# A recurrent mixer kernel: opening of the first chunk, last step sizes and the rows of the low step-size product

**Trace summary.** The page is one execution under the profiler, slowest core; times in us unless marked ns, Lnnn a source line. Parts: engine busy times, 40 slices in busy tenths (PEclk is TensorE's granted clock), DMA queues, the critical chain, the costliest instruction groups (busy, mean ns, idle before and its releaser), DMA issues.

```text
span 2741.1 us, 41647 instructions
## 1 busy us (share of the span) xinstructions
PE 2650.1 (97%) x14980; PEld 1529.4 (56%) x14980; DVE 2393.4 (87%) x2900; ACT 1584.7 (58%) x2657; POOL 1999.0 (73%) x957
## 2 busy tenths in 40 slices
PE   6999999899999999999999999989999998999999
PEld 3545555355555555555555555556666665565644
DVE  5978887699999998888888888899999999999920
ACT  4445535666666667777777777755555555444500
POOL 2302223188899898989898988989899898999811
PEclk9999999999999999999999999999999998999999
DMA  7755476244555545454454546565654657666541
GB/s 247 236 177 192 143 261 212 102 164 149 179 174 179 182 129 160 128 157 135 140 153 139 155 124 171 177 187 133 164 145 134 166 132 242 180 180 186 157 126 58
DMA packets 338798, 449.10 MB, mean 164 GB/s; under 512 B 170592, under 2 KB 181088, under 8 KB 334496
## 3 DMA queue, kind: packets, MB, share of 16 engines
q1 hardware_dynamic: 338592, 446.43, 54.5%
HBM read 312.39 MB, written 133.96 MB: 163 GB/s over the span
## 4 chain that ended last, share of the span: by engine, by line
PE 36%; DVE 29%; issue 10%; POOL 2%; DMA 1%; SPq 1%; ACT 0%; DVEq 0%; POOLq 0%; ACTq 0%
DVE inj L1555 16%; DVE ysum L1575 9%; PE main_bank L1794 7%; PE main_bank L1796 7%; PE xtp_turned L1752 6%; PE main_bank L1870 4%; PE misc_bank L1796 4%; PE misc_bank L1794 4%; PE misc_bank L1870 2%; POOL inj L1699 1%; DVE work L1609 1%; DMA gs_s<-work 1%; PE main_bank L1805 1%; DVE us L1584 1%; DVE xa L1620 1%
## 5 line engine op out<-in xcount | busy, mean ns | idle before, releaser
L1699 POOL TENSOR_TENSOR inj<-dd,bb 128x2048 f32<-128x2048 f32 x255 | 1156.8, 4537 | 170.1 <-PE xtp_turned L1752 169.2
L1752 PE MATMUL xtp_turned<-ident,inj 128*128 128x128 f32 x4096 | 626.3, 276 | 39.8 <-DVE inj L1555 30.5
L1555 DVE TENSOR_TENSOR_SCAN inj<-ssm_decay,carry,inj 128x512 f32<-128x512 f32 x512 | 651.7, 1273 | 2.8 <-ACT ssm_decay L1405 2.2
L1555 DVE TENSOR_TENSOR_SCAN inj<-main_decay,carry,inj 128x512 f32<-128x512 f32 x512 | 648.3, 1266 | 1.5 <-ACT main_decay L1405 1.3
L1752 PEld LDWEIGHTS xtp_turned<-ident,inj 128*128 128x128 f32 x4096 | 504.1, 142 | 253.1 <-DVE inj L1555 79.1
L1575 DVE SCALAR_TENSOR_TENSOR ysum<-xtp_turned,cT,ysum 128x512 f32<-128x512 f32 x707 | 517.1, 732 | 94.8 <-PE xtp_turned L1752 94.0
L1405 ACT ACTIVATE main_decay<-dd,aneg 128x512 f32<-128x512 f32 x511 | 351.4, 688 | 386.4 <-DVE inj L1555 386.0
L1405 ACT ACTIVATE ssm_decay<-dd,aneg 128x512 f32<-128x512 f32 x511 | 352.5, 690 | 302.7 <-DVE inj L1555 301.6
L1794 PE MATMUL main_bank<-xx,work 128*128 128x512 f16 x936 | 354.8, 379 | 0.2 <-ACT work L1418 0.2
L1796 PE MATMUL main_bank<-xx,work 128*128 128x512 f16 x936 | 354.8, 379 | 0.0
L1712 POOL TENSOR_TENSOR ysum<-ysum,work 128x512 f32<-128x512 f32 x239 | 305.8, 1280 | 10.5 <-ACT work L1451 10.5
(11 more groups left out here) (210 smaller groups left out, 3953.1 us busy)
## 6 DMA issues: line engine op xcount, KB each, us to landing
bb<-bt_s SPq DMA_DIRECT2D x128, 512.0 KB, 6.0
work<-w_s SPq DMA_DIRECT2D x48, 512.0 KB, 3.9
work<-in_gu_q SPq DMA_DIRECT2D x88, 256.0 KB, 3.4
u_s<-inj SPq DMA_DIRECT2D x64, 256.0 KB, 4.4
dd<-dt_s SPq DMA_DIRECT2D x32, 512.0 KB, 7.6
gs_s<-work SPq DMA_DIRECT2D x64, 256.0 KB, 6.4
us<-u_s SPq DMA_DIRECT2D x60, 256.0 KB, 5.6
gs<-gs_s SPq DMA_DIRECT2D x60, 256.0 KB, 6.4
```

What stands on the lines that cost most here:

```text
L1555: v.tensor_tensor_scan(inj[:, s % RING, j, :], decay[j % 2][:, :], inj[:, s % RING, j, :], carry[:, step % G * J + j, n:n + 1], ALU.mult, ...
L1699: pool.tensor_tensor(inj[:, e % RING, :, :], dub[:, step % 2, :, :], bb[:, e % (2 * B_PAIRS):e % (2 * B_PAIRS) + 1, :].broadcast_to([P, J, ...
L1752: mm = pe.transpose(turned[t % 2][:, j * P:(j + 1) * P], inj[:, s % RING, j, t * P:(t + 1) * P], ident[:, :])
```

**Timings so far.**

| what | value |
|---|---|
| median of 3 runs | 2741.14 us (2740.27 to 2741.88) |
| the profiled execution's own time | 2742.86 us |
| its span, first to last instruction | 2741.1 us |
| busy in the span | PE 97%, VectorE (DVE) 87%, GpSimd (POOL) 73%, ScalarE (ACT) 58% |
| first block ends | near 549.4 us |

**Reference program.**

```
xn   = layernorm(x)
proj = xn @ W_in.T                      # 2048 channels x, 2048 channels gate
u    = silu(causal_conv4(proj_x))
ts, B, C = split(u @ W_x.T, 64, 16, 16), each RMS-normalised
dt   = softplus(ts @ W_dt.T + b_dt)     # the step sizes, 2048 channels
state = state * exp(dt * A) + dt * u * B    (scan over tokens, 16 states per channel)
s    = ((C . state) + u * D) * silu(gate) @ W_out.T
g    = silu(ffn(xn))                    # 4-bit weights plus low-rank terms
out  = x + s * g
```

**Modification.** Three things are put together.

In the opening PE waits for the identity alone (a semaphore of its own, `f_id`). The four normalised tiles of chunk 0 have four places (in `ab`), the eight turned groups eight places in seven banks, so that groups do not wait for each other. Before the first group PE does 36 products of zeros, after each second one 3 more. ScalarE's copies of weight 1 move behind the eight groups. The loads of lr_a move from the head of SP's queue to steps 0 and 1, those of g_b to step 3, the readers of lr_a from steps 3 and 4 to 4 and 5.

For the last chunk's step sizes ScalarE makes |z| from PSUM (`size`), and Exp with a scale of -1; VectorE makes only the max (`positive`). An activation table with both exp and ln is loaded by hand ahead. Gate products have a bank each; between two step-size products stand two pieces instead of three, the rest behind; gate tanh, gates and decays come in another order, and the decays wait for gates that used their banks.

The low step-size product is given 128 rows; the lower 64 rows of its weights are set to zero once.

```diff
+            xn_first = ab[:, :, :, :].rearrange("p a j t -> p (a j t)").rearrange("p (i h) -> p i h", h=H)
+            xtp_first = [b[:, :].rearrange("p (a b) -> p a b", b=P)
+                         for b in (xtp0, xtp1, misc0, misc1, main1, main2, main0)] + [xtp[0]]
+            gate_bank = (main2, main0, ssm, main1)
@@ sync
-                    for dst, src in ((ident, ident_in), (wx_sb, wx), (cw, convw), (cb, convb), (bd, bdt), (al, alog),
-                                     (dsk, dskip)):
+                    sp.dma_start(ident[:], ident_in).then_inc(f_id, 16)
+                    for dst, src in ((cw, convw), (cb, convb), (wx_sb, wx), (bd, bdt), (al, alog), (dsk, dskip)):
                         sp.dma_start(dst[:], src).then_inc(f_const, 16)
-                    for m in range(2):
-                        for r in range(3):
-                            sp.dma_start(araw[:, m * HK:(m + 1) * HK, r * LR:(r + 1) * LR],
-                                         lr_a[m]).then_inc(f_a, 16)
-                    for r in range(4):
-                        sp.dma_start(braw[r * LR:(r + 1) * LR, :], g_b).then_inc(f_b, 16)
...
+                        if u < 2:
+                            for r in range(3):
+                                sp.dma_start(araw[:, u * HK:(u + 1) * HK, r * LR:(r + 1) * LR],
+                                             lr_a[u]).then_inc(f_a, 16)
+                        if u == 3:
+                            for r in range(4):
+                                sp.dma_start(braw[r * LR:(r + 1) * LR, :], g_b).then_inc(f_b, 16)
...
-                    store_dt(C - 1, 0)
-                    store_gate(0)
-                    store_dt(C - 1, 1)
-                    store_dt(C - 1, 2)
-                    store_gate(1)
-                    store_dt(C - 1, 3)
-                    store_gate(2)
+                    for g in range(G):
+                        store_dt(C - 1, g)
+                    for u in range(EARLY - 1):
+                        store_gate(u)
@@ scalar
+                    def size(w):
+                        k = (C - 1) * G + w // J
+                        act.wait_ge(f_z, LEAD + 6 + w + 1)
+                        if w < 2 * J:
+                            act.wait_ge(f_dt, LEAD + min(k - 1, G * (C - 1)))
+                        else:
+                            act.wait_ge(f_dv, LEAD + k - 1 - G * (C - 1))
+                        act.activation(ab[:, k % 2, w % J, :], misc[((DT + 2) * (C - 1) + 2 + w) % 2][:, :], ACT.Abs,
+                                       bias=bd[:, w:w + 1], scale=1.0 / WS).then_inc(f_nab, 1)
...
+                        act.activation(ab[:, k % 2, w % J, :], ab[:, k % 2, w % J, :], ACT.Exp, scale=-1.0
+                                       ).then_inc(f_ex, 1)
...
-                    for w in range(2):
-                        weight_high(w)
+                    weight_high(0)
                     for h in range(2 * TPC):
                         high(h)
+                    weight_high(1)
...
+                    act.preload_act_table_set("natural_log_exp_and_others")
                     turn_ts(C - 1)
                     low_high(4)
...
+                    for w in range(DT + 1):
+                        if w < DT:
+                            size(w)
+                        if w:
+                            exp_size(w - 1)
+                            if w % J == 0:
+                                log(C - 1, w // J - 1)
+                        if w in (5, 13):
+                            low_high(5 if w == 5 else 6)
+                    gate_tanh(0)
+                    low_high(7)
+                    gate_tanh(1)
+                    act.wait_ge(z_in, LEAD + 64)
+                    gate_high(2, gr[:, :])
                     gate_tanh(2)
+                    gate_high(3, gr_next[:, :])
                     act.wait_ge(s_dt[0], LEAD + 32)
                     for j in range(2):
+                        act.wait_ge(z_g, LEAD + j + 2)
                         act.activation(decay[j][:, :], dtb[:, 0, j, :], ACT.Exp, scale=aneg[:, j, 0:1]).then_inc(s_dec, 1)
@@ vector
+                    def positive(w):
+                        k = (C - 1) * G + w // J
+                        v.wait_ge(f_pre, LEAD + (C - 1) * DT + w + 1)
+                        v.wait_ge(f_ds[k % 3], LEAD + 16 * (k // 3))
+                        v.tensor_scalar(mx[k % 3][:, w % J, :], misc[((DT + 2) * (C - 1) + 2 + w) % 2][:, :],
+                                        bdw[:, w:w + 1], 0.0, ALU.add, ALU.max).then_inc(f_z, 1)
...
+                    for t in range(TPC):
+                        scaled(0, t)
+                    for h in range(2 * TPC):
+                        low(h)
+                    v.wait_ge(f_const, LEAD + 96)
...
+                            v.memset(wd[R:2 * R, 1, :], 0.0).then_inc(f_bl, 1)
...
                     for w in range(DT):
-                        negative(C - 1, w)
...
+                        positive(w)
+                        if w in (6, 14):
+                            low_low(5 if w == 6 else 6)
                         if w in (6, 10, 14):
                             dt_sum((w - 6) // 4)
...
                     dt_sum(G - 1)
+                    gate(0)
+                    low_low(7)
+                    gate(1)
                     gate(2)
@@ tensor
-                        pe.matmul(misc[m % 2][:, :], wd[0:R, 1, w * P:(w + 1) * P], tsb[0:R, c % 2, :], start=False,
+                        pe.matmul(misc[m % 2][:, :], wd[:, 1, w * P:(w + 1) * P], tsb[:, c % 2, :], start=False,
                                   stop=True).then_inc(f_pre, 1)
...
+                    def warm(n):
+                        for _ in range(n):
+                            pe.matmul(ssm[:, :], zero[:, 0:P], zero[:, :], start=True, stop=True, skip_group_check=True)
+
-                    pe.wait_ge(f_const, LEAD + 112)
                     pe.wait_ge(f_z, LEAD + 1)
+                    warm(WARM)
+                    pe.wait_ge(f_id, LEAD + 16)
                     for h in range(2 * TPC):
                         turn_x(h)
+                        if h % 2:
+                            warm(WARM_MORE)
...
                     for w in range(DT):
                         dt_product(C - 1, w)
-                        for m in range(3 * w, 3 * w + 3):
...
+                        for m in range(2 * w, 2 * w + 2):
+                            between(m)
+                    for m in range(2 * DT, 6 * HK):
+                        between(m)
```

More of the change, by code:

```diff
@@ L65 @@
 EARLY = C
+WARM, WARM_MORE = 36, 3
 FF0 = GATES - EARLY
@@ L513, in gate_tanh @@
                         least(act, z_g, u)
-                        act.activation(ex[:, :], bank[(u + 1) % 2][:, :], ACT.Tanh, scale=0.5 / WS).then_inc(z_ex, 1)
+                        act.activation(ex[:, :], gate_bank[u][:, :], ACT.Tanh, scale=0.5 / WS).then_inc(z_ex, 1)
                     root(0)
-                    for w in range(2):
-                        weight_high(w)
+                    weight_high(0)
                     for h in range(2 * TPC):
                         high(h)
+                    weight_high(1)
                     for u in range(LAST + 2):
@@ L709, in gate @@
                         least(v, z_st[u % 2], u // 2 * 16)
-                        v.scalar_tensor_tensor(gout[:, u % 2, :], ex[:, :], 1.0, bank[(u + 1) % 2][:, :],
+                        v.scalar_tensor_tensor(gout[:, u % 2, :], ex[:, :], 1.0, gate_bank[u][:, :],
                                                ALU.add, ALU.mult).then_inc(z_g, 1)
@@ L772, in _ @@
                                 negative(c - 1, w)
-                        if u == 4:
+                        if u == 5:
                             v.wait_ge(f_ap, LEAD + 4)
@@ L878, in turn_x @@
                         pe.wait_ge(f_xn, LEAD + i + 1)
-                        least(pe, f_xl, h - 1)
+                        if h >= 2 * TPC:
+                            least(pe, f_xl, h - 1)
+                        elif h == 2 * TPC - 1:
+                            pe.wait_ge(f_xl, LEAD + 1)
                         for k in range(4):
-                            mm = pe.transpose(xtp[h % 2][:, k, :], xn[:, i % 2, (4 * half + k) * P:(4 * half + k + 1) * P],
+                            mm = pe.transpose(xtp_of(h)[:, k, :], xn_of(i)[:, (4 * half + k) * P:(4 * half + k + 1) * P],
                                               ident[:, :])
@@ L902, in w_x @@
                         if w == 0:
+                            if c == 0:
+                                pe.wait_ge(f_const, LEAD + 96)
                             least(pe, f_sm, c)
@@ L948, in gate_product @@
                     def gate_product(u, h):
-                        if h == 0:
-                            least(pe, z_g, u - 1)
+                        if u == 2 and h == 0:
+                            pe.wait_ge(f_sm, LEAD + C)
                         if u == 0 and h % 4 == 0:
```

(16 more changed lines are left out.)

72 lines of the change are left out of this document (24 added, 48 removed).

**Forecast.** TensorE was taken to bound the first block's middle, hand-overs its last stretch, and VectorE, GpSimd and TensorE the second block. 8.9 + 9.6 + 11.1 = 29.6 us off the 2741.14 median gave 2711.5, range 2706 to 2721.

**Effect.** New time over old: 0.9923, so faster.

The changed kernel takes 2720.44 us, median of 4 runs (2720.01 to 2720.82); the kernel before took 2741.51 beside it (4 runs, 2740.27 to 2742.32). The ratio is 0.9923, 95% interval 0.9906 to 0.9941: 21.1 us faster, where 29.6 were forecast. The profiled execution took 2720.82, with a span of 2718.7.

A forecast was written before the change was run, and what follows sets the result against it.

The forecast's parts named there:

- Low product, 9.6: Step-size products in the middle: with 128 rows each pair spares 0.20 us, 48 times, 9.6 us on TensorE's continuous stretch.
- The rival that the gap is the bank's price: Step-size pairs: the 0.31 us spacing remains and the low product's change does nothing; 2721 us, chance 0.05.
- Last step sizes, 11.1: Last step-size stretch: eight table loads go and VectorE does one step a column; second block starts 11.1 us earlier.
- The rival that this stretch stays: Last stretch: table loads around Ln or sums before columns leave a gain of 1 to 4; 2718.5 to 2721.5, chance 0.12.
- Opening, 8.9: First chunk's start: unit 0 begins 6.0 us earlier and, at full clock, spares 2.9 us more; 8.9 us together.
- scaled tiles from 15.76, four at 0.77, done by 18.8: Opening, VectorE: the four normalised tiles finish by 18.8 us, then eight subtractions let unit 0 start at 24.0.
- unit 0 at full clock spares 2.9: Opening, first projection unit on TensorE: 5.18 us at full clock instead of 8.06, sparing 2.9 us.
- The first rival (clock not up): Opening: transposes and gaps keep TensorE's clock low, gain only 0.3 to 3; 2717.5 to 2720 us, chance 0.15.
- Is it kept?: First chunk after the opening: weights ready 5 us or more ahead, the rest hidden by TensorE's 6.05 us a unit.
- Border near 142: TensorE's wait for a reloaded weight near 142 us hangs on untouched queue order, so it moves along unchanged.
- Second block, 0: Second block: only its start shifts; TensorE, idle 2.3 us, might keep 2.4 GHz, but 0 is booked, bound 2.6.
- Slower by late weights: First chunk: moved loads run between weight loads and units wait for weights; 2745 to 2750 us, chance 0.03.

The follow-up runs named there:

- pool_later: The changed kernel with GpSimd's first weight subtraction made to wait for the four normalised tiles; 2722.41 us, ratio 0.992.
- hold: The changed kernel with 12 more products of zeros behind the last turned group, ahead of unit 0; 2720.12 us, ratio 0.9916.
- opening_only: The kernel before with the new opening alone, zeros and moved loads included; 2740.69 us, ratio 0.9993.
- loads_back: The changed kernel with the lr_a and g_b loads back behind the constants at the queue's head, as in the kernel before; 4.4 us above the changed kernel.
- low_only: The kernel before with the 128-row low step-size product and its cleared lower half alone; 2733.24 us, ratio 0.9967.
- no_zeros: The changed kernel without any product of zeros in the opening; 2720.86 us, ratio 0.9923.

**Why the prediction came out as it did.**

Median 2720.44, inside the range of 2706 to 2721 and at its edge; forecast 2711.5. Of the 8.9 us between them, 7.2 are in the span (22.4 gained of 29.6 forecast), 1.3 come from the profiled execution of before being 1.7 above its median and the changed one's 0.4, and 0.3 from the time outside the span. By the steps of the prediction:

**Low product, 9.6.** Right: 9.4 from the first pair to the last stretch, 9.2 alone, the pair 0.43 wide. The rival that the gap is the bank's price is out.

**Last step sizes, 11.1.** Right in mechanism and size: 10.9. The last Ln ended near 515.1, 35.8 us into the stretch (528.8, 35.4 in, forecast). The rival that this stretch stays is out: no load stands around an Ln.

**Opening, 8.9.** Off by 3.5 at unit 3 (5.45). The step "scaled tiles from 15.76, four at 0.77, done by 18.8" was mis-sized: they took 4.80, since GpSimd's first subtraction, which the earlier trace rows have at 17.63, lies inside the time that I gave them; `pool_later` shows 2.98 without it. The step "unit 0 at full clock spares 2.9" gave 1.2, since I priced no idle time of PE between the last group and unit 0 (2.50); `hold` shows 5.18 with that gap closed. (The split behind it, 14 x 0.427 + 10 x 0.216, comes to 8.14 and not 8.06; the 2.9 does not use it.) The first rival (clock not up) was right only in that last part: the changed kernel's transposes ran fast.

**"Is it kept?"** This is the step that failed in kind. I made the weights ready for PE and called the rest hidden by PE's 6.05 us a unit. The consumer that matters is not PE but ScalarE, which takes the raw weight in order ahead of the tanh, and behind it VectorE, which is full for the next 24 us. In the changed kernel it cost little (5.45 at unit 3, 4.6 at the first step-size product); that its smaller start is the reason is not shown, since `hold` had 7.2 at unit 3 and 6.7 at that product. `pool_later` had the 8.6 that I forecast, and kept 2.3 at unit 17 and 2.5 at the first step-size product: with the forecast opening the forecast time did not come. `opening_only` has 6.7 at unit 3, 2.5 at that product, 3.2 at the start of the second block and nothing measurable at the end. What decides in one execution between 2.0 and 4.5 us at unit 9 with the same program stays open.

**Border near 142.** "It moves along, unchanged": PE waited 4.34 us for the reload in the changed kernel, 4.19 before. From unit 16 to unit 17 the kernels took 8.9 to 10.6 us (10.4 before, 10.5 after), in no order that I can tie to an edit: a part of what their spans differ by.

**Second block, 0.** It took 2.6 us more in the profiled executions. Its first unit gained less than the bound (24 products in 7.03, before 7.95). That PE "might keep 2.4 GHz" came true in some executions only: PE was idle for 2.09 us here and 2.08 in `loads_back`, which had 5.34.

```profile
528.69 5.34 PE L1820 MATMUL main_bank<-xx,work 128*128 128x512 f16 x24 [2.08 <-PEq L293]
```

Part of the loss is at the first slots, where VectorE waits 2.52 for a store (1.00 before). This block took 2191.4 us before, 2191.9 in `low_only`, 2192.4 in `loads_back`, 2192.8 in `hold` and 2193.6 to 2194.5 in the changed kernel and the other nine. Both parts alone, opening and last stretch, have the longer form; no edit, no shift of the start and no speed of the first unit orders them. What sets it stays open. It took the last 3 us of `opening_only`'s lead.

**Slower by late weights**, the rival on the other side, did not come: a raw weight's lateness takes back 1 to 9 us of lead between units 3 and 9, but as a chain that PE can't get ahead of, not as a wait at each unit.

No version tried is clearly faster than the changed kernel. `hold` has the shortest profiled span (2715.4, of the fastest of its four runs), and its runs cannot be told from the changed kernel's (2720.12 against 2720.44).

**What to carry to other kernels.**

A start won for the busiest engine is worth no more than the lead that the engines behind it can follow. Before booking it, go down the next units, find the engine that takes a DMA ahead of what feeds the others, and compare the times of that load with and without the gain. Where a second engine is 92% busy behind it (22.18 of 24 us here), a late hand-over was not made up. Take the parts apart on the chip: two of the three bring most of the gain here (10.5 and 10.1 us by the medians of their session), and the third had none that could be told from no change by itself. And before reading 2 us of lead from one execution, look at two executions of the same program: here they differed by 2.5.

**What the runs showed of the hardware.**

- Transposes alone raised TensorE's clock: with no other product before them, 8 took 1.94 us at the start and, 4.9 us later, 4 took 0.60. In the kernel before the same transposes with idle time between them stayed at the low level until unit 0. The Trainium skill, TensorE: Matmul & The Clock Gate, "Part 4: PE-mode transpose", says that they don't count as busy in the same way and that the full clock doesn't come for them; this case's trace disagrees.
- An idle time of 1.02 us ahead of unit 0 left TensorE at 2.4 GHz (`pool_later`, `opening_only`: 24 products in 5.17 to 5.18 us); 2.50 and 2.82 us did not (6.86 and 6.50). Ahead of the second block both came behind the same idle time: 24 products in 5.34 behind 2.08, 2.09 and 2.17 us (`loads_back`, `no_zeros`, `hold`), and in 7.03 behind 2.07 to 2.09 (the changed kernel and six others). So the idle time alone does not decide.
- VectorE's tensor_scalar was held up while GpSimd ran a tensor_tensor: a 128x64 one took 2.05 us in the changed kernel and 0.18 in `pool_later`, and the fourth of the normalised tiles 2.62 instead of 0.81. VectorE's subtractions with one input in PSUM were not: 0.68 in `pool_later` beside GpSimd's L840 (19.18 to 21.31), 0.67 in the changed kernel, where GpSimd stood idle. The Trainium skill, SBUF — State Buffer, "SBUF: two separate sides", describes a pair of ports that the two engines share as an exclusive lock, for VectorE's fast forms and, against a GpSimd operation that reads SBUF, for those with two SBUF inputs; these rows agree with it.
- A product of 64 rows between two of 128 costs 0.10 us on either side; with 128 rows, half of them zeros, it costs nothing.
